# Cross-head attention: values projected with tokens on the partitions and brought to their rows through DRAM

**Profiler page.** The page is one execution under the profiler, slowest core; times in us unless marked ns, Lnnn a source line. Parts: engine busy times, 40 slices in busy tenths (PEclk is TensorE's granted clock), DMA queues, the critical chain, the costliest instruction groups (busy, mean ns, idle before and its releaser), DMA issues. The chain is left out here.

```text
span 1561.2 us, 40735 instructions
## 1 busy us (share of the span) xinstructions
PE 1319.5 (85%) x14887; PEld 993.4 (64%) x14911; DVE 1076.2 (69%) x2237; ACT 793.6 (51%) x1487; POOL 542.2 (35%) x672
## 2 busy tenths in 40 slices
PE   5899999996856699999999999999721699999566
PEld 3677777774233488888888888888511344444344
DVE  4877777775988677777777777777469344444577
ACT  2344444443955455555555555555332366666355
POOL 3233333332545212222222222221145466666223
PEclk9999999997966799999999999999855799999899
DMA  7020200000000620000000000000042433334674
GB/s 291 2 83 2 83 2 3 2 2 1 0 0 0 170 56 12 9 9 8 9 9 9 12 9 9 9 9 9 10 155 61 179 131 134 132 128 131 199 215 145
DMA packets 35017, 95.22 MB, mean 61 GB/s; under 512 B 5296, under 2 KB 14640, under 8 KB 33712
## 3 DMA queue, kind: packets, MB, share of 16 engines
q1 hardware_dynamic: 24496, 63.10, 12.4%
q0 software_dynamic: 9216, 28.32, 5.3%
q10 hardware_dynamic: 1152, 1.64, 0.3%
HBM read 65.78 MB, written 27.26 MB: 60 GB/s over the span
## 5 line engine op out<-in xcount | busy, mean ns | idle before, releaser
L1146 POOL TENSOR_TENSOR normed<-probs,inv 128x512 f32<-128x512 f32 x64 | 66.7, 1042 | 469.7 <-DVE inv L1234 469.7
L85 PE MATMUL ps_p<-h1T_hi,wqkv_hi 128*128 128x256 bf16 x768 | 211.8, 276 | 7.5 <-DVE h1T_lo L1179 5.3
L86 PE MATMUL ps_p<-h1T_lo,wqkv_hi 128*128 128x256 bf16 x768 | 210.6, 274 | 0.0
L87 PE MATMUL ps_p<-h1T_hi,wqkv_lo 128*128 128x256 bf16 x768 | 210.5, 274 | 0.0
L1066 ACT COPY qkv<-ps_p 64x512 f32<-64x512 f32 x192 | 110.6, 576 | 146.6 <-PE ps_p L87 146.5
L1249 DVE TENSOR_TENSOR oT_lo<-ps_o,oT_hi 64x256 bf16<-64x256 f32 x256 | 108.0, 422 | 83.0 <-ACT oT_hi L1111 80.4
L1188 DVE COPY qkv<-ps_p 64x512 f32<-64x512 f32 x192 | 131.0, 684 | 8.3 <-PE ps_p L87 3.6
L1749 ACT COPY ps_eu<-bias_e 128x1024 f32 x72 | 73.1, 1017 | 93.6 <-DVE g L1786 81.1
L1825 PE MATMUL ps_eu<-we_hi,xT_hi 128*128 x288 | 110.7, 384 | 5.9 <-issue 2.3
L1111 ACT CAST oT_hi<-ps_o 64x256 bf16<-64x256 f32 x256 | 93.8, 366 | 33.6 <-PE ps_o L1355 31.3
L1825 PE MATMUL ps_eu<-we_hi,xT_lo 128*128 x286 | 109.4, 383 | 0.8
(11 more groups left out here) (288 smaller groups left out, 3719.2 us busy)
## 6 DMA issues: line engine op xcount, KB each, us to landing
pair_g<-gated_rows SPq DMA_DIRECT2D x32, 512.0 KB, 4.0
patches<-patches_in SPq DMA_DIRECT2D x3, 3072.0 KB, 10.0
stage_we<-we_in SPq DMA_DIRECT2D x16, 512.0 KB, 4.6
qkv<-fold_in SPq DMA_DIRECT2D x2, 2048.0 KB, 17.8
h_rows<-h SPq DMA_DIRECT2D x32, 128.0 KB, 1.7
bias_e<-be_in SPq DMA_DIRECT2D x1, 4096.0 KB, 14.7
tower_out<-c_final SPq DMA_DIRECT2D x32, 128.0 KB, 3.3
patches<-patches_in SPq DMA_DIRECT2D x1, 2304.0 KB, 7.9
```

The lines of the kernel that those rows point to most:

```text
L85: nc.tensor.matmul(out, sh, mh, start=first and k == 0, stop=False)
L86: nc.tensor.matmul(out, sh, ml, start=False, stop=False)
L87: ins = nc.tensor.matmul(out, sl, mh, start=False, stop=last and k == n - 1)
```

**Old kernel.**

- median of 3 runs: 1565.29 us (1564.76 to 1565.97)
- the profiled execution, its own time: 1562.99 us
- its span in the trace: 1561.2 us
- busy over the span: PE, PEld, DVE, ACT, POOL: 1319.5, 993.4, 1076.2, 793.6, 542.2 us
- the cross-head attention in the trace: from about 550 to about 1142 us
- DMA traffic between 640 and 1000 us: 9 GB/s

**Reference program.**

```python
q = jnp.einsum('bxy,iyk->bxik', x, Wq).reshape(h, b, t, hs)
k = jnp.einsum('bxy,iyk->bxik', x, Wk).reshape(h, b, t, hs)
v = jnp.einsum('bxy,iyk->bxik', x, Wv).reshape(h, b, t, hs)
wei = jnp.einsum('hbqd,hbkd->hbqk', q, k) * hs ** (-0.5)
wei = jnp.where(causal, wei, -jnp.inf)
wei = jax.nn.softmax(wei, axis=-1)
out = jnp.einsum('hbqk,hbkd->hbqd', wei, v)
out = out.reshape(b, t, h * hs)
out = out @ proj_w.T + proj_b
```

**Change tried.** Projection steps 0 to 7 (queries and keys) keep their matmuls, but the keys are now written in the order (token, head) within a group, and the causal table is permuted in its rows alone. Steps 8 to 11 (values) swap the operands: 128 tokens are the stationary operand and 512 weight columns the moving one, so that tokens lie on the partitions. ScalarE alone copies the result to v_tok. For each half of a block (128 tokens) one transfer stores v_tok to a table in DRAM (4 KB per token), and a second one loads it as rows of one token and head (256 bytes each), 128 rows to a column of v_in. The value transposes, their PSUM tile and the copy to v_rows are gone, and probs x values reads v_in. The stores of h_rows, a loop before, are issued in turn with these transfers on SP. The diff, two short hunks left out:

```diff
@@ -936,6 +936,8 @@
     R = 3 * HEADS1 * DK1 // MACRO
     QKV = 3 * HEADS1 * DK1
     OC = HEADS1 * DK1 // P
+    VR = 8
+    value_rows = nc.dram_tensor("value_rows", (TOKENS * HEADS1, DK1), F32, kind="Internal").ap()
     with ExitStack() as c:
         def sb(name, shape, dt=F32):
             return S["sb"](name, shape, dt, c)
@@ -944,10 +946,12 @@
             return S["ps"](name, shape, dt, c)
 
 
-        qkv = [sb(f"qkv{par}", [P, 3, GROUPS, HEADS1, 4]) for par in range(2)]
+        qkv = [sb(f"qkv{par}", [P, 2, GROUPS, HEADS1 * 4]) for par in range(2)]
+        v_tok = sb("v_tok", [P, 2, HEADS1 * DK1])
+        v_in = sb("v_in", [P, 2, 16, DK1])
         w_hi, w_lo = sb("wqkv1_hi", [P, DC * QKV], BF16), sb("wqkv1_lo", [P, DC * QKV], BF16)
         wp_hi, wp_lo = sb("wp1_hi", [P, OC * DIM], BF16), sb("wp1_lo", [P, OC * DIM], BF16)
-        stage = qkv[1][:, :, :, :, :].rearrange("p x g i t -> p (x g i t)")
+        stage = qkv[1][:, :, :, :].rearrange("p x g n -> p (x g n)")
         stage_w = stage[:, 0:DC * QKV].rearrange("p (kk n) -> p kk n", kk=DC)
         stage_p = stage[:, DC * QKV:DC * QKV + OC * DIM]
 
@@ -984,7 +987,6 @@
         ps_p = [ps(f"ps_p{u}", [P, 2, MACRO]) for u in range(2)]
         ps_s = ps("ps_s1", [P, 512])
         ps_t = ps("ps_t1", [P, 512])
-        ps_v = ps("ps_v1", [P, 512])
         ps_o = ps("ps_o1", [P, 512])
         ps_y = ps("ps_y1", [P, 512])
 
@@ -992,8 +994,24 @@
         s = {n: S["sem"](n) for n in (
             "a1_consts", "fold0", "fold1", "h_out", "gate_in", "a1_w_hi", "a1_w_lo", "hs_ready", "hb_ready", "a1_tr_done",
             "a1_hT_hi", "a1_hT_lo", "proj_done", "proj_act", "proj_dve", "a1_scores", "a1_shift",
-            "a1_probs", "a1_inv", "a1_normed", "a1_pT_done", "a1_pT", "a1_vT_done", "v_rows_ready", "a1_pv", "oT_hi_ready", "oT_lo_ready", "a1_out", "a1_res", "a1_var",
+            "a1_probs", "a1_inv", "a1_normed", "a1_pT_done", "a1_pT", "v_out0", "v_out1", "v_in0", "v_in1", "a1_pv", "oT_hi_ready", "oT_lo_ready", "a1_out", "a1_res", "a1_var",
             "a1_rstd", "a1_norm", "g_rows", "g_trans", "g_hT", "g_logit")}
+
+        def places(par, r, odd):
+
+            if r < 4:
+                i = 4 * r + odd
+                return qkv[par][0:64, 0, :, :].rearrange("p g (i t) -> p i g t", t=4)[:, i:i + 3:2]
+            i = 4 * (r - 4) + odd
+            return qkv[par][0:64, 1, :, :].rearrange("p g (t i) -> p i g t", t=4)[:, i:i + 3:2]
+
+        def moved_by_act(m, r):
+
+            return R * m + r + 1
+
+        def moved_by_dve(m, r):
+
+            return VR * m + min(r + 1, VR)
 
         def rows(m):
 
@@ -1026,9 +1044,32 @@
                 sp.wait_ge(s["a1_w_lo"], 8)
                 fold(1)
 
-                with sp.Fori(0, TILES) as j:
-                    sp.wait_ge(s["a1_norm"], j + 1)
-                    sp.dma_start(S["h_rows"][bass.ts(j, P), :], h[:, j, :]).then_inc(s["h_out"], 16)
+                def store(j):
+                    if on(j, TILES):
+                        sp.wait_ge(s["a1_norm"], j + 1)
+                        sp.dma_start(S["h_rows"][j * P:(j + 1) * P, :], h[:, j, :]).then_inc(s["h_out"], 16)
+
+                def values(m, jj):
+
+                    tokens = slice(m * MACRO + jj * P, m * MACRO + (jj + 1) * P)
+                    first_row = tokens.start * HEADS1
+                    sp.wait_ge(s["proj_act"], moved_by_act(m, VR + 2 * jj + 1))
+                    sp.dma_start(value_rows.rearrange("(x i) d -> x (i d)", i=HEADS1)[tokens, :],
+                                 v_tok[:, jj, :]).then_inc(s[f"v_out{jj}"], 16)
+                    sp.wait_ge(s[f"v_out{jj}"], 16 * (m + 1))
+                    if m:
+                        sp.wait_ge(s["a1_pv"], 4 * (m - 1) + 2 * jj + 2)
+                    sp.dma_start(v_in[:, jj, :, :],
+                                 value_rows[first_row:first_row + P * HEADS1, :].rearrange("(c p) d -> p c d", p=P)
+                                 ).then_inc(s[f"v_in{jj}"], 16)
+
+                for m in range(M + 2):
+                    store(2 * m - 3)
+                    if m < M:
+                        values(m, 0)
+                        values(m, 1)
+                    store(2 * m - 2)
+
                 sp.wait_ge(s["h_out"], 16 * TILES)
                 sp.wait_ge(s["gate_in"], 16 * len(S["gate_consts"]))
 
@@ -1058,14 +1099,21 @@
                 def evacuate(m, par, r):
 
                     wait(act, s["proj_done"], R * m + r + 1)
-                    if r == 0:
-                        wait(act, s["a1_vT_done"], 4 * (m - 1))
-                        if isinstance(m, int) and m == 1:
-                            act.wait_ge(s["a1_w_lo"], 8)
-                    i = 4 * (r % 4)
-                    nc.scalar.copy(qkv[par][0:64, r // 4, :, i:i + 3:2, :].rearrange("p g a t -> p a g t"),
-                                   ps_p[r % 2][0:64, :, :].rearrange("p a (g t) -> p a g t", t=4)
-                                   ).then_inc(s["proj_act"], 1)
+                    if r >= VR:
+
+                        jj, col = (r - VR) // 2, r % 2 * 512
+                        if r % 2 == 0:
+                            wait(act, s[f"v_out{jj}"], 16 * m)
+                        nc.scalar.copy(v_tok[:, jj, col:col + 512], ps_p[r % 2][:, :, :].rearrange("p a n -> p (a n)")
+                                       ).then_inc(s["proj_act"], 1)
+                    else:
+                        if r == 0:
+                            wait(act, s["a1_scores"], 4 * (m - 1))
+                            if m == 1:
+                                act.wait_ge(s["a1_w_lo"], 8)
+                        nc.scalar.copy(places(par, r, 0),
+                                       ps_p[r % 2][0:64, :, :].rearrange("p a (g t) -> p a g t", t=4)
+                                       ).then_inc(s["proj_act"], 1)
                     if isinstance(m, int) and m == 0 and r % 2:
                         high((r + 3) // 2)
 
@@ -1110,10 +1158,6 @@
                                 for ip in range(2):
                                     ins = nc.scalar.copy(dst[64 * ip:64 * ip + 64, pp], src[64 * pp:64 * pp + 64, ip])
                             ins.then_inc(s["oT_hi_ready"], 1)
-                        if on(k, UNITS):
-                            wait(act, s["a1_vT_done"], k + 1)
-                            wait(act, s["a1_pv"], k)
-                            nc.scalar.copy(v_rows[:, :], ps_v[:, :]).then_inc(s["v_rows_ready"], 1)
                         if on(m, M):
                             evacuate(m, par, 3 * u + 2)
                         if u == 1 and on(m + 1, M):
@@ -1181,13 +1225,13 @@
 
                 def evacuate(m, par, r):
 
-                    wait(dve, s["proj_done"], R * m + r + 1)
-                    if r == 0:
-                        wait(dve, s["a1_vT_done"], 4 * (m - 1))
-                    i = 4 * (r % 4) + 1
-                    nc.vector.tensor_copy(qkv[par][0:64, r // 4, :, i:i + 3:2, :].rearrange("p g a t -> p a g t"),
-                                          ps_p[r % 2][64:128, :, :].rearrange("p a (g t) -> p a g t", t=4)
-                                          ).then_inc(s["proj_dve"], 1)
+                    if r < VR:
+                        wait(dve, s["proj_done"], R * m + r + 1)
+                        if r == 0:
+                            wait(dve, s["a1_scores"], 4 * (m - 1))
+                        nc.vector.tensor_copy(places(par, r, 1),
+                                              ps_p[r % 2][64:128, :, :].rearrange("p a (g t) -> p a g t", t=4)
+                                              ).then_inc(s["proj_dve"], 1)
                     if isinstance(m, int) and m == 0 and r % 2:
                         low((r + 3) // 2)
 
@@ -1280,10 +1324,24 @@
                     if r == 0:
                         wait(pe, s["a1_hT_hi"], m + 1)
                         wait(pe, s["a1_hT_lo"], m + 1)
-                    if isinstance(m, int) and m == 0 and r % 2 == 0:
-                        pe.wait_ge(s["a1_w_lo"], r // 2 + 1)
-                    wait(pe, s["proj_act"], R * m + r - 1)
-                    wait(pe, s["proj_dve"], R * m + r - 1)
+                    if m == 0 and (r % 2 == 0 or r == VR + 1):
+                        pe.wait_ge(s["a1_w_lo"], r // 2 + 1 if r < VR else r - 3)
+                    if r >= 2:
+                        wait(pe, s["proj_act"], moved_by_act(m, r - 2))
+                        wait(pe, s["proj_dve"], moved_by_dve(m, r - 2))
+                    else:
+                        wait(pe, s["proj_act"], moved_by_act(m - 1, R - 2 + r))
+                        wait(pe, s["proj_dve"], moved_by_dve(m - 1, R - 2 + r))
+                    if r >= VR:
+
+                        jj, col = (r - VR) // 2, 2 * HEADS1 * DK1 + r % 2 * 512
+                        x = [(hT_hi[par][:, kk, jj * P:(jj + 1) * P], hT_lo[par][:, kk, jj * P:(jj + 1) * P])
+                             for kk in range(DC)]
```

(39 more changed lines are left out.)

**Effect.** New time over old: 1.0023, so close to no change.

The changed kernel takes 1568.6 us (median of 8 runs, 1566.59 to 1570.69) against 1564.78 us of the kernel before in the same comparison; the ratio is 1.0023, 95% interval 1.0013 to 1.0034. It is slower by about 4 us, where 39 us less were forecast. The profiled execution took 1566.59 us, its span is 1564.8 us.

What follows compares the result with a forecast made beforehand. The prediction took TensorE to bound the stage: 64 units x 0.65 us of value transposes gave 41 us, cut to 39 us for the last block's waits on chains, so 1526 us, range 1517 to 1541.

Steps and rivals of the forecast that it cites:

- 64 x 0.65 us: TensorE's program in the stage: eight value transposes fewer in each of 64 units, 41 us off in all.
- VectorE's slack: Key copies writing with a stride of 64 bytes may slow down; VectorE, with 268 us of work in 360, covers that.
- the greatest danger: Value transfers through DRAM: load 8.3 us, store about 4 us; values land 14 us after projection, wanted 18 us later.
- the worst case: Value loads at 126 ns per packet take 16 us, 40 us per block, ending near 1622 us; slower had chance 0.05.
- in the sum: Whole stage: 41 us from 64 units, a little less for the last block, 39 us in all.
- the 65 ns: Value loads: cost per packet, taken from queue q10, making a load of 2048 rows 8.3 us.

**Why the prediction was wrong.**

**The main cause.** The change did take 0.65 us of value transposes out of each of 64 units of TensorE's program, but in half of the units TensorE then waited for the gate rows (rows of h that GpSimd copies to the tile g_rows and TensorE transposes at the end of every second unit). They are copied behind the multiplication of the probabilities, at the end of a chain that begins with probs x values in the unit before and runs through ScalarE (high halves of the output), VectorE (low halves, a copy of queries or keys, the maximum, the subtraction), ScalarE again (exponentials), VectorE (the sums) and GpSimd. The chain takes 10.6 us, and in the kernel before TensorE came for its result 0.24 us after it was there. The change took 1.3 us out of TensorE's side of that stretch and nothing out of the chain. Moving the copy of the gate rows ahead of the multiplication, one edit on GpSimd, brought the changed kernel from 1.0023 to 0.9885 of the kernel before, about 22 us, of which 18 us lie in the 14 steady blocks (2 to 15); the same edit on the kernel before gave 7.6 us, and there none in the steady blocks.

**The step that failed.** The prediction said that TensorE bounds the stage, being busy for all of 360 us, that VectorE with 268 us and ScalarE with 202 us of work are not the limit, and that 64 x 0.65 us therefore come off the time. It did say that time is added where TensorE starts to wait, but looked for new waits at the transfers alone. That TensorE bounded the stage before was right; that the other engines' smaller work leaves it the only bound afterwards was the step that failed. A busy share says how much work an engine has, not how long a chain through several engines in fixed program orders takes. TensorE was busy all the time because the chain fitted under its program with 0.24 us to spare. Slack had to be looked for at each wait of TensorE, in the timeline, and it was read from the shares.

**The account of a steady block**, 36.35 us before. Forecast: 2.6 us less. With the gate rows copied first and the keys written in runs again it took 33.89 us, 2.46 us less, so the size of the gain was right to 0.14 us, with all the transfers running. Of it the change as it stands keeps 0.51 us; 1.29 us are the wait for the gate rows (35.85 to 34.56 us when they are copied first) and 0.67 us the strided keys (34.56 to 33.89). Over 14 blocks that is 7 us kept, 18 us and 9 us lost. The two shares depend on the order in which they are undone: the keys alone gave 0.52 us, because TensorE then waited longer for the gate rows. What else is missing from the forecast lies at the start of the stage.

**The strided copies of the keys.** The prediction had them, and let VectorE's slack cover them. VectorE had the time, but two of the copies lie on the chain above, and one holds up the first projection of values. A key copy went from 0.69 to 1.02 us on VectorE and from 0.58 to 1.0 us on ScalarE. The kernel before with strided keys alone took 1572.79 us against 1566.24 us, which is 6.5 us, and the changed kernel with keys in runs 1562.64 us. The Trainium skill, on the page "SBUF — State Buffer", section "Door 1: The DMA port swizzle", says that SBUF has lines of 16 bytes and that accesses that cross to a new line pay; the copies in runs of 16 bytes and those of single elements 64 bytes apart agree with it, at 1.5 times the duration on VectorE and 1.7 times on ScalarE.

**The transfers.** They were taken for the greatest danger, with 8.3 us for a load and 16 us in the worst case. A load landed in 4.1 us and a store in 2.6 us, and in the steady blocks TensorE never waited for them. The page "DMA: Bandwidth & Descriptors" of the Trainium skill, section "Specifications", asks for at least 512 bytes in a transfer for the full rate; here 512 KB in rows of 256 bytes landed in 4.1 us and 512 KB of pair_g in 4.0 us, so no loss was to be seen at this size, and the measurement decides.

**The start of the stage was not in the sum.** The first store of values was issued half a microsecond behind a load of 2 MB, took 14 us instead of 2.6, and TensorE waited 6.7 us for the first values. With that load issued later block 1 took 31.71 us instead of 39.88, and the kernel about 8 us less. Another 5.7 us went into the projection of block 0: TensorE's waits there come to 8.4 us instead of 4.3, and seven matmuls of 512 columns ran 0.43 us apart instead of 0.22, at the lower clock (0.50), which is 1.5 us. The largest new wait, 2.9 us, is for VectorE's splitting of the output weights, which this step doesn't read: the change makes projection step 10 wait for seven split pieces (`r - 3`), while the weights of queries, keys and values are the first six. No run took this wait out.

The lower clock cost more than that. It stood at 0.50 also from the first scores of the stage on and again after the wait for the first values. The first unit of block 1 took 7.97 us where the kernel before took 5.87, the second 15.88 us where it took 7.90; with 0.65 us of transposes gone from each, and the wait of 6.7 us taken off, 2.75 and 1.9 us more remain. Together about 6 us of the 14 us lost at the start are the clock, an estimate from these times; the last two units of block 1 gained 0.65 and 0.69 us as forecast. No run put the later load together with the other two edits.

**Why it came out slower and not merely the same.** 7 us were kept in the steady blocks and 1 us in the last, and over 14 us were lost at the start; the stage also began 1.7 us earlier in the profiled execution, and the last logits were 4.7 us later.

**What to carry to other kernels.**

Before crediting work taken off a fully busy engine, look at each of its waits in the timeline of one period and measure how long ahead of it the awaited result was there; the smallest of these slacks, not the busy share of the others, is about what the removal brings at that place until that chain is shortened as well. In a fixed program order a short, long-ready copy behind a late operation makes everyone who needs the copy late: issue it first. And a new transfer is to be looked at in the start-up too, where it may queue behind a big load, and every wait count that the change rewrites is to be checked against what the step reads.

**What the runs showed of the hardware that had not been expected.**

2048 rows of 256 bytes from DRAM to 128 partitions landed in 4.1 us, and the added packets took 26 ns each on average, not the 65 ns that was taken from another queue. Copies from PSUM that write single 4-byte elements 64 bytes apart take 1.02 us on VectorE and 1.0 us on ScalarE, where runs of 16 bytes take 0.69 and 0.58 us. A store that lands in 2.6 us in the median took 14 us when it was issued half a microsecond behind a load of 2 MB on the same engine's queue, and 2.6 us with that load issued later. After waits of 2.9 to 6.7 us at the start of the stage TensorE was granted the lower clock (0.50), and there the scores' group of 32 matmuls took 1.97 us instead of 1.15.
